# Node norms of a graph block: one product for all batches on VectorE and ScalarE instead of one per group on GpSimd

## What was changed

The scratch `power` grows from 4 rows to one per group and so keeps all sums. GpSimd's product per group is gone, and with it VectorE's wait for it. Behind the last power, ScalarE takes the root of all 256 sums per partition at once; VectorE, behind its last unit vectors, makes the reciprocal, the Newton step and the product with the sums, five operations of 256 elements. The roots for the unit vectors are made as before, from a row of `power` that the group's number now addresses. The ends of the loops change in their text only: they run over the same groups.

```diff
-        power = sb("power", [P, 4, NQ])
+        power = sb("power", [P, NG + LEAD + 1, NQ])
...
+        all_guess = own_bank[:, N // 2:N].rearrange("p (g k) -> p g k", g=NG)
+        all_inv = own_bank[:, 0:N // 2].rearrange("p (g k) -> p g k", g=NG)
+        all_power = power[:, LEAD:LEAD + NG, 0:G * NC]
+        all_norm = node_norm[:].rearrange("p (g j) c -> p g (j c)", j=G)
...
@@ GpSimd
-                if LEAD <= i - 1 < NG + LEAD:
-
-                    pool.wait_ge(inv_ready, q)
-                    nc.gpsimd.tensor_tensor(
-                        node_norm[:, bass.ds((q - 1 - LEAD) * G, G), :].rearrange("p b c -> p (b c)"),
-                        power[:, (i - 1) % 4, 0:G * NC], inv[:, (i - 1) % NS, 0:G * NC],
-                        ALU.mult).then_inc(norm_kept, 1)
...
-            with pool.Fori(5, 33, 4) as q:
+            with pool.Fori(5, 30, 4) as q:
...
@@ ScalarE
-                    nc.scalar.activation(root[:, i % 2], power[:, i % 4], ACT.Sqrt).then_inc(root_ready, 1)
+                    nc.scalar.activation(root[:, i % 2], power[:, q], ACT.Sqrt).then_inc(root_ready, 1)
...
-            for q in range(33, NG + 4):
+            for q in range(33, NG + LEAD):
                 first_half(q, q)
+            act.wait_ge(power_ready, NG + LEAD)
+            nc.scalar.activation(all_norm, all_power, ACT.Sqrt).then_inc(norms_rooted, 1)
+            first_half(NG + LEAD, NG + LEAD)
...
-            act.wait_ge(norm_kept, NG)
+            act.wait_ge(norm_kept, 1)
...
@@ VectorE
-                newton = rsqrt_newton(power[:, i % 4], root[:, i % 2], first_guess, inv_t, inv[:, i % NS],
+                newton = rsqrt_newton(power[:, q], root[:, i % 2], first_guess, inv_t, inv[:, i % NS],
...
-                    add_eps = nc.vector.tensor_scalar_add(power[:, i % 4, var_cols], mean_var[:, i % 4, :, 1], EPS)
+                    add_eps = nc.vector.tensor_scalar_add(power[:, q, var_cols], mean_var[:, i % 4, :, 1], EPS)
...
-                    if i >= LEAD + 4:
-                        dve.wait_ge(norm_kept, q - LEAD - 3)
...
-                    nc.vector.tensor_scalar_max(power[:, i % 4, 0:G * NC], small[:, 0:G * NC],
+                    nc.vector.tensor_scalar_max(power[:, q, 0:G * NC], small[:, 0:G * NC],
                                                 1e-24).then_inc(power_ready, 1)
...
+            half_t, more_t = (sim[:, k, 0:N // 2].rearrange("p (g k) -> p g k", g=NG) for k in (1, 2))
+            dve.wait_ge(norms_rooted, 1)
+            step(nc.vector.reciprocal(all_guess, all_norm))
+            step(nc.vector.scalar_tensor_tensor(out=half_t, in0=all_power, scalar=-0.5, in1=all_guess,
+                                                op0=ALU.mult, op1=ALU.mult))
+            step(nc.vector.tensor_tensor(more_t, half_t, all_guess, ALU.mult))
+            step(nc.vector.scalar_tensor_tensor(out=all_inv, in0=more_t, scalar=1.5, in1=all_guess,
+                                                op0=ALU.add, op1=ALU.mult))
+            nc.vector.tensor_tensor(all_norm, all_power, all_inv, ALU.mult).then_inc(norm_kept, 1)
 
             dve.wait_ge(gram_done, 1)
```

More of the change, by code:

```diff
@@ L179, in adaptive_gcn_block @@
         power_ready = sem("power_ready")
+        norms_rooted = sem("norms_rooted")
         root_ready = sem("root_ready")
@@ L398, in _ @@
                 first_half(q, q)
-            with act.Fori(5, 33, 4) as q:
+            with act.Fori(5, 30, 4) as q:
                 for i in range(5, 9):
                     first_half(q + (i - 5), i)
-            for q in range(33, NG + 4):
+            for q in range(33, NG + LEAD):
                 first_half(q, q)
+            act.wait_ge(power_ready, NG + LEAD)
+            nc.scalar.activation(all_norm, all_power, ACT.Sqrt).then_inc(norms_rooted, 1)
+            first_half(NG + LEAD, NG + LEAD)
             def keep_xw(b):
@@ L574, in _ @@
                 first_half(q, q)
-            with dve.Fori(6, 30, 4) as q:
+            with dve.Fori(6, 27, 4) as q:
                 for i in range(6, 10):
@@ L913, in _ @@
                 first_half(q, q)
-            with pe.Fori(5, 33, 4) as q:
+            with pe.Fori(5, 30, 4) as q:
                 for i in range(5, 9):
```

## What the kernel has to compute

```python
def _ada_gcn(xn, weight, bias):            # xn: N=512 nodes, B=64 batches, L=128
    x_norm = xn / jnp.maximum(jnp.linalg.norm(xn, axis=-1, keepdims=True), 1e-12)
    mean_sim = jnp.einsum('nbl,mbl->nm', x_norm, x_norm) / B
    ...                                    # keep the 153 most similar nodes of each row: A; deg = A.sum(axis=0)
    An = dinv[:, None] * A * dinv[None, :]
    xw = jnp.einsum('nbl,lo->nbo', xn, weight)
    return jnp.einsum('sd,sbl->dbl', An, xw) + bias

h = jnp.maximum(_layernorm(x, axis=-1), 0.0)          # x: (64, 128, 512) f32, norm over the nodes
x = x + jnp.transpose(_ada_gcn(jnp.transpose(h, (2, 0, 1)), adj, L0_gnn_bias), (1, 2, 0))
```

## Where the time went without the edit

| | |
|---|---|
| time, median of 3 (lowest to highest) | 378.55 us (376.94 to 378.81) |
| profiled execution: its time, its span | 377.14 us, 375.2 us |
| TensorE busy | 353.5 us, 94% |
| VectorE, ScalarE, GpSimd busy | 240.6, 238.5, 219.8 us |
| GpSimd busy from 50 to 100 us | 50.00 of 50.00 us |
| TensorE busy from 50 to 100 us | 48.66 of 50.00 us |
| granted TensorE clock | 1.00 |

### One profiled run, no edit

The page is one execution under the profiler, slowest core; times in us unless marked ns, Lnnn a source line. Parts: engine busy times, 40 slices in busy tenths (PEclk is TensorE's granted clock), DMA queues, the critical chain, the costliest instruction groups (busy, mean ns, idle before and its releaser), DMA issues.

```text
span 375.2 us, 11088 instructions
## 1 busy us (share of the span) xinstructions
PE 353.5 (94%) x3254; PEld 236.6 (63%) x3254; DVE 240.6 (64%) x693; ACT 238.5 (64%) x401; POOL 219.8 (59%) x237
## 2 busy tenths in 40 slices
PE   2489999999999999999998999999999999999996
PEld 0368878787878787899997444444444444444442
DVE  5878887787878764399957454545545545455442
ACT  2989998888989884388879444443444434444440
POOL 0799999999999998510301643444444434444430
PEclk9999999999999999999999999999999999999999
DMA  6433433334343106000000255666566766556622
GB/s 231 163 121 117 148 128 112 112 112 130 124 137 112 56 1 225 2 2 3 3 2 3 89 193 190 200 224 209 191 193 190 224 200 202 204 183 218 223 112 112
DMA packets 26450, 50.64 MB, mean 135 GB/s; under 512 B 1728, under 2 KB 1856, under 8 KB 26432
## 3 DMA queue, kind: packets, MB, share of 16 engines
q1 hardware_dynamic: 26432, 50.40, 40.9%
HBM read 33.62 MB, written 16.78 MB: 134 GB/s over the span
## 4 chain that ended last, share of the span: by engine, by line
PE 90%; ACT 3%; DVE 2%; DMA 2%; issue 1%; SPq 0%; ACTq 0%; DVEq 0%
PE gram L997 11%; PE gram L998 11%; PE gram L999 11%; PE gram L900 10%; PE bank L864 8%; PE gram L905 6%; PE gram L907 6%; PE cross L902 4%; PE own_bank L999 4%; PE own_bank L998 4%; PE own_bank L997 4%; DMA x_ring<-in_x_dram 2%; PE bank L928 2%; PE bank L929 2%; PE bank L930 2%; PE small L883 2%
## 5 line engine op out<-in xcount | busy, mean ns | idle before, releaser
L337 POOL TENSOR_TENSOR parts<-wide,parts 128x512 f32 x64 | 74.0, 1159 | 101.7 <-ACT parts L412 101.7
L412 ACT ACTIVATE parts<-wide 128x512 f32 (+1 forms) x64 | 40.4, 633 | 85.4 <-DVE wide L814 85.4
L900 PE MATMUL gram<-parts 128*128 (+4 forms) x256 | 77.1, 303 | 1.0
L310 POOL TENSOR_TENSOR parts<-wide,parts 128x512 f32 (+1 forms) x64 | 74.7, 1170 | 3.7 <-ACT parts L378 3.7
L825 DVE SCALAR_TENSOR_TENSOR h_ring<-gram,out_scale,x_ring 128x512 f32<-128x512 f32 x48 | 36.0, 751 | 63.5 <-PE gram L999 63.5
L997 PE MATMUL gram<-an_hi,parts 128*128 128x512 f16 x192 | 72.8, 379 | 1.4 <-ACT parts L408 1.4
L305 POOL TENSOR_TENSOR squares_lo<-squares 128x512 f16<-128x512 f32 x64 | 67.2, 1050 | 10.3 <-ACT squares L372 10.3
L998 PE MATMUL gram<-an_hi,parts 128*128 128x512 f16 x192 | 72.8, 379 | 0.0
L999 PE MATMUL gram<-an_lo,parts 128*128 128x512 f16 x192 | 72.8, 379 | 0.0
L902 PE MATMUL cross<-parts 128*128 (+1 forms) x256 | 56.4, 220 | 0.0
L378 ACT ACTIVATE parts<-wide 128x512 f32 (+1 forms) x64 | 39.8, 623 | 22.2 <-DVE wide L514 22.2
(11 more groups left out here) (144 smaller groups left out, 687.0 us busy)
## 6 DMA issues: line engine op xcount, KB each, us to landing
x_ring<-in_x_dram SPq DMA_DIRECT2D x63, 512.0 KB, 4.0
out_dram<-h_ring SPq DMA_DIRECT2D x31, 512.0 KB, 3.0
x_ring<-in_x_dram SPq DMA_DIRECT2D x2, 256.0 KB, 2.7
out_dram<-h_ring SPq DMA_DIRECT2D x2, 256.0 KB, 2.0
w<-in_adj_dram SPq DMA_DIRECT2D x1, 64.0 KB, 5.4
bias_t<-in_L_gnn_bias_dram SPq DMA_DIRECT2D x1, 0.5 KB, 5.6
```

What stands on the lines that cost most here:

```text
L310: nc.gpsimd.tensor_tensor(parts[:, b, 1, :], wide[:, k], parts[:, b, 0, :], ALU.subtract).then_inc(lo_ready, 1)
L337: nc.gpsimd.tensor_tensor(parts[:, b, 1, :], wide[:, k], parts[:, b, 0, :], ALU.subtract).then_inc(xw_lo, 1)
L900: nc.tensor.matmul(gram_row[i], hi_i, parts[:, b, 0, i * P:N], start=False, stop=final and i == NC - 1, skip_group_check=True)
```

## Expected

GpSimd was taken to bound the first half; 29 groups at 0.10 us give 2.9 us, less about 0.4 us, a gain of 2.5 us, from 378.55 to 376.0 us, range 373.8 to 378.5.

## On the chip

The edit saved 1.0% of the run time.

| | before | after |
|---|---|---|
| time, median | 377.86 us (6 runs) | 373.64 us (6 runs, 373.27 to 374.51) |
| profiled execution: time, span | 377.14, 375.2 us | 373.27, 371.5 us |
| GpSimd busy, operations | 219.8 us, 237 | 214.7 us, 205 |
| VectorE busy | 240.6 us | 244.4 us |

The ratio is 0.9895, 95% interval 0.9872 to 0.9917: faster by 1.05%, or 4.2 us. The forecast was 376.0 us with a range from 373.8 to 378.5: the direction was right, the time came out 2.4 us lower, and it lies 0.2 us under the range. Of the 2.4 us, 1.7 are a gain that was forecast too small (2.5 against 4.2 us); the other 0.7 are the level of the kernel before, 378.55 us by three runs and 377.86 by six.

What follows compares the result with a forecast made beforehand.

Steps and rivals of the forecast that it cites:

- GpSimd as the bound: First half, 32 pipelined groups: GpSimd sets the pace, having waited only 0.9 us between 20 and 148 us.
- Its worth, 29 x 0.16 = 4.6 us: First half: removing one 128x8 product a group frees 0.16 us of GpSimd in each of 29, 4.6 us.
- Behind the stage: After the first half: nothing changes behind 160 us.
- TensorE as a cap on the gain: First half: TensorE's slack of 0.22 us a group, less 0.07 us for loop-turn issue, limits the gain to 0.15 us.
- 0.10 us a group: First half: the gain taken for each of 29 groups, 2.9 us in all.
- 0.4 us more for engines that can't follow: First half: about 0.4 us taken off the gain where the other engines can't follow at once.
- Added work off the path: Before the gram ends: one ScalarE root and five VectorE operations, about 2 us, fit in VectorE's 5.89 us idle.
- The other side: First half: addresses lengthen VectorE's serial chain 0.25 us a group, it becomes the bound, 380.6 us; chance of slower 0.07.

## Looking back

### Why the forecast had the direction right and the size too small

**The main cause.** GpSimd set the pace of the first half, and the change took one small product out of each of its groups, 0.16 us from start to start. Once TensorE had caught up with GpSimd, the group took 4.23 us instead of 4.39, and the kernel 373.6 instead of 377.9 us. With the product put back alone (its result unused, VectorE not waiting for it) the kernel took 378.1 us, as before the change (ratio 1.000, interval 0.9982 to 1.0018); with two products 382.8 us.

**GpSimd as the bound: right.** The forecast read it from GpSimd's idle column, 0.9 us in 128 us, although TensorE looked as busy. What held the stage up showed there, in an engine without idle time, and not in the list of waits, where GpSimd was not named once as what TensorE waited for.

**Its worth, 29 x 0.16 = 4.6 us: right.** The measured gain is 4.2 us, with an interval of 3.1 to 4.8 us, and from one product a group to none it is 378.1 less 373.6 = 4.5 us (4.0 us by the ratios, each to its own kernel before). The distance between starts was the measure; with the 215 ns that each row gave as its length, the sum would have been 6.2 us. Of the profiled pair, 3.94 us are gained on TensorE's chain between 47 and 148 us, which is 23 groups of 0.17 us; before that TensorE runs at 4.12 us a group in both kernels, working off what GpSimd has ready. Behind the stage both take the same time, 210.76 and 210.77 us from the first transposes behind the gram matrix to VectorE's last operation, as the forecast had it.

The Trainium skill, GPSIMD Engine Reference, section 3.1 (Elementwise — side-by-side cycle accounting), says that a two-input elementwise operation takes GpSimd about 2.6 cycles an element and VectorE 1; its 4497 ns for 2048 elements, taken in proportion, give an estimate of 1124 ns for 512. The trace agrees for one of the two kinds: the subtract of the unit vectors (f32 less f16) holds GpSimd for 1.11 to 1.12 us from start to start, the split of the squares for 1.00 us. Two of each make the 4.23 us of a group.

**TensorE as a cap on the gain: wrong, and the step that failed.** The forecast allowed TensorE 0.22 us of slack a group (one gap of 0.25 us between two starts, where 0.03 is usual) and took from it 0.07 us, the 0.29 us of issue at each turn of its loop, as time "that GpSimd can't give back". That left 0.15 us, or 4.4 us in all. Then it used 0.10 us a group for no reason that a row gave, which is 1.5 us less, and took off 0.4 us more for engines that can't follow: 2.5 us. The rows showed 0.16 us a group instead, all of GpSimd's product; whether the 0.4 us exist can't be told, since 4.6 less 4.2 us lies inside the interval.

The slack was larger than the forecast had it. Four groups took TensorE 17.56 us and would take 4 x 4.12 = 16.48 us at its own pace, so it had 0.27 us a group to spare, and the time lost at the turn is a part of these 0.27 us, not a charge on them. It was not TensorE's own: with GpSimd's work cut further (in every second batch it split only 384 of 512 columns of the squares), it was gone from the chain, TensorE ran at 4.12 us a group through every turn, and the kernel took 371.25 us, 2.4 us less than the changed one. TensorE's floor is thus 4.12 us, and the 0.16 us fitted in. The trace of before said so: from 26.7 to 47.3 us, while it had work ready, TensorE ran five groups at 4.12 us with no issue, and a turn of its loop lies in that stretch, at 39.06 us, four groups before the one at 56.24 us. GpSimd took 4.39 us a group at the same time. From the chain of the kernel before (start, us, what), and then from its timeline:

```profile
34.94 0.88 PE bank L864 x8
39.06 0.88 PE bank L864 x8
43.18 0.88 PE bank L864 x8
```

```profile
36.57 0.20 POOL L315 TENSOR_TENSOR node_norm<-power,inv 128x8 f32 x1
...
40.96 0.21 POOL L315 TENSOR_TENSOR node_norm<-power,inv 128x8 f32 x1
```

In the changed kernel the turns from 72 us on show 0.23 us of issue, since GpSimd is still the bound. Why the wait shows at the turn as issue rather than as a wait for GpSimd was not tested.

**Added work off the path: right, its size wrong.** The forecast gave the block about 2 us, six times a 256-element operation of 0.31 us. VectorE alone took 3.6 us (150.15 to 153.73 us), of which the reciprocal of 256 elements was 1.75 us; the other operations took 0.42 us each. ScalarE's root took 0.40 us. Of VectorE's 5.89 us of idle time 2.38 us are left, so it still cost nothing. The reciprocal of 10 elements, 0.22 us beside 0.16 us for its neighbours, hides this price.

The Trainium skill, VectorE: DVE Perf Modes, section "First, the fixed hardware budget", says that the reciprocal is an iterative divide with a repeat count of 8; it gives no time for it. The trace agrees in kind: from 10 to 256 elements the reciprocal grew by 6.2 ns an element ((1750 - 222) / 246), the product by 1.1 ns; that is a factor of 6, not 8.

**The other side, addresses that lengthen VectorE's chain by 0.25 us a group until it is the bound, at 380.6 us: a real cost, but off the path.** The 2 us that this rival put on the time were worked out from no row. A wait for nothing but VectorE's own last operation appeared before one of the addressed operations, 0.18 us each and 18 times in 21 groups (these two rows are the changed kernel's waits between 50 and 140 us; the kernel before has no row like the first):

```profile
DVE power L521 <- DVE own_bank L558: 3.3, 18, 0.3
DVE own_bank L477 <- ACT root L384: 7.1, 22, 0.9
```

The addresses are its likely cause, though no run changed them alone. Of the 20 operations of that line in this window, 18 stand in the loop and 2 behind it, with a fixed address (these carry their input's shape in the row); there are 18 waits, and the line has register operations, which it had not in the kernel before:

```profile
L521 DVE TENSOR_SCALAR power<-own_bank x20: 158/160/161, 50.0 to 130.1; 128x2 f32 x18, 128x2 f32<-128x2 f32 x2
L521 DVEq FUSED_REGOPS  x17: 69/69/75, 54.0 to 121.4; - x17
```

VectorE had room for it: its wait for ScalarE's root fell from 8.7 to 7.1 us in the same window, and the kernel with these addresses and the product back on GpSimd was as fast as the one before, ratio 1.000 with an interval of 0.9982 to 1.0018.

### What to carry to other kernels

When two engines look full, take each one's own pace from a stretch where it has work ready, and the bound from the one without idle time; the gain runs until the pace of the next engine, here from 4.39 to 4.23 us with TensorE at 4.12. Small gaps of the waiting engine, issue time at a loop's turn among them, are no floor before a run with the other engine relieved has shown them to stay. A small operation on the engine that sets the pace costs its distance between starts, every time, and is best batched where another engine idles, with a row of its own for each operation's size: a reciprocal does not scale like a product.

### What the runs showed of the hardware

- A 128x8 product on GpSimd reads 215 ns and costs 0.16 us; two in a row cost 0.31 us.
- A reciprocal on VectorE took 0.22 us for 128x10 and 1.75 us for 128x256 elements, a product 0.16 and 0.42 us.
- Issue time at the turn of TensorE's loop (0.29 us before, 0.23 us after) was absent at 39.06 us, while TensorE had work ready, and went to nothing throughout once GpSimd had less to do.
- The second group's input landed 0.8 us later in the changed kernel's trace than in that of before (VectorE's statistics at 7.11 against 6.28 us). It is not the change: the changed kernel with one product back, with two, and with less of the squares split had them at 7.17, 7.92 and 6.38 us. On GpSimd the first low part starts 0.97 us later (20.70 against 19.73 us) and the eighth only 0.05 us later (35.49 against 35.44 us): three products of 0.16 us are gone by then, and the kernel before waited 0.40 us for ScalarE. So the profiled pair shows less than the products' whole 4.6 us.
